# A one-layer vision transformer on 8 cores: tile 1's pixels in three transfers, and a new order of turns, expert matmuls and class sums

## The chip, the cores and the metric

The kernel runs on 8 cores of one Trainium2 chip. Each core computes 4 of the 32 images by itself; no core waits for another. The metric is the device time in microseconds of the slowest core.

## The reference

```python
h = einsum('bnc,ec->bne', patches(x), W_proj) + b_proj        # 64 patches of 768 numbers, D = 192
h = concatenate([cls_tok, h], axis=1)                         # 65 tokens for each image
h = h + attention(layernorm(h))                               # 12 heads of 64, causal, biases
h = h + ffn(layernorm(h))
...
def ffn(x2):                                                  # 8 experts and one shared expert
    scores = sigmoid(x2 @ gate_weight.T); s = scores + gate_bias
    # best 2 of 4 groups by their sum, then best 2 experts: idx
    w = scores[idx] / (sum(scores[idx]) + 1e-6)
    h1, h3 = einsum('td,eid->tei', x2, w1), einsum('td,eid->tei', x2, w3)
    y = einsum('tei,edi,te->td', silu(h1) * h3, w2, cw)       # cw holds w at idx, 0 elsewhere
    return y + silu(x2 @ sw1.T) * (x2 @ sw3.T) @ sw2.T
```

## The kernel before, in words

**Tiles.** A core's 256 patch tokens are two tiles of 128 tokens, tile 0 and tile 1 (`t`). The class token is a third, small path: before attention it is the same row for all images, and for the causal mask it attends to itself alone. All experts are computed for all tokens and weighted afterwards. D = 192 is cut into a part of 128 (names ending in `_a`) and one of 64 (`_d`); a `_d` matmul uses 64 rows of the array, and two of them (rows 0 to 63 and 64 to 127) are issued as a pair.

**What sets the order.** It is written out by hand: each engine has one list of instructions and runs it in that order, and semaphores (`wait_ge`, `then_inc`) order the engines against one another. An engine that waits holds up everything behind it in its list.

**Loads.** All big loads go through SP's queue (L186 to L201): three transfers of the patch weights with tile 0's pixels (`pix0`, 320 KB each, two of the six chunks of 128 pixel values), two of tile 1's pixels (`pix1`, 192 KB each, three chunks), then `wqk` in two halves of 588 KB (`d_qk`), `wv`, `wo`, `wffn` in three, `w2`. From the second half of `wqk` on, SP waits for an earlier pixel transfer before each.

**The front.** `embed(t, chunks)` (L305) is six matmuls for each tile, one for each chunk; each fp32 matmul shows as two records in the trace. The PE list (L534 to L555) embeds tile 0, then tile 1 (L551, L553), then turns tile 0 with `turn_tile` (L323; two transposes, "parts", by `turn`, L321), then does the queries and keys of tile 0: `queries_and_keys_a` (L338 from `x_a`, L346 from `xs_a`) and `_d` (L355, L357). The other engines: when a tile is embedded, VectorE takes its mean and variance (`deviation`, L741 to L747), GpSimd the inverse root (L222), VectorE writes the normalised `xn` in two parts (L752, L753), PE turns them, ScalarE copies the first part to `x_a` (L620), and VectorE subtracts the class token's column: `xs_d` (L761) and `xs_a` (L764). VectorE's list has tile 1's `BN_STATS` (L741) ahead of tile 0's `xs_d` and `xs_a`, because `shifted_tokens(0)` is called from within `deviation(1, ...)` (L887).

**The middle.** Scores, softmax, values, `attend`, and `project(t)` (L467), all led by PE.

**The expert part.** PE (L581 to L614): `project(1)`, the turn of tile 0's second normalisation, two small turns of the class token (L585), then experts. `FFN` (L159) numbers eight pieces of work n: n = 0 is three experts on tile 0 and the class token, n = 1 the same three on tile 1, n = 2 to 7 are one expert each on all 257 columns. For each n there are the `_a` matmuls (`hidden_a`, L503), the `_d` matmuls (`hidden_d`, L513), then ScalarE's silu (L672) and VectorE's product (L857), counted by `f_prod`. The pieces share four pairs of PSUM banks, so from n = 4 on `hidden_a(n)` waits until n - 3 products are done (L497). The gate is three small matmul pairs (`gate_a`, L480; `gate_d`, L485: g = 0 and 1 for the tiles, 2 for the class token); from it ScalarE takes an exponential (L715) and VectorE routes (16 short steps, L837 to L851, with products 0 and 1 called after steps 8 and 15).

**The end.** `down` (L526) multiplies by `w2`, two matmuls for each of nine experts; VectorE adds the eighteen results to `y_out` (L868, L871), and after the sixteenth the class token's (L923). The class token's own sum of nine rows is made on GpSimd (L283 to L296, `hidc` and `ysum`), and a matmul with ones adds over the partitions (`class_down`, L532).

Of the kernel before, what the change touches and what calls it, by code (L numbers as in the profile page):

```python
# [8 lines left out]
ALU = mybir.AluOpType  # L9
# [3 lines left out]
P = 128  # L13
# [7 lines left out]
def vit_tower(nc, first, second, rows, rows_b, w_qk, w_v, w_o, w_ffn, w_2, out):  # L21
# [25 lines left out]
    with ExitStack() as ctx:  # L47
# [9 lines left out]
        def bank(n):  # L57
# [92 lines left out]
        f_done, f_silu, f_prod, ysum_done, y_done, y_added, yc_done, yc_kept = (sem(n) for n in (  # L150
            "f_done", "f_silu", "f_prod", "ysum_done", "y_done", "y_added", "yc_done", "yc_kept"))
# [33 lines left out]
        def _(sp):  # L185
            for n in range(3):  # L186
                sp.dma_start(pix0[:, 2 * n:2 * n + 2, :], first[n]).then_inc(d_pix0[n], 16)
            for n in range(2):
                sp.dma_start(pix1[:, 3 * n:3 * n + 3, :], second[n]).then_inc(d_pix1[n], 16)

            sp.dma_start(wqk[:, 0, :], w_qk[0]).then_inc(d_qk[0], 16)
            sp.wait_ge(d_pix0[1], 16)
            sp.dma_start(wqk[:, 1, :], w_qk[1]).then_inc(d_qk[1], 16)
# [4 lines left out]
            sp.wait_ge(d_pix1[1], 16)  # L198
# [13 lines left out]
        def _(pool):  # L212
# [30 lines left out]
            pool.wait_ge(d_qk[0], 16)  # L243
# [33 lines left out]

            pool.wait_ge(d_w2, 16)
            for c0, prod in ((0, 1), (3, 5), (6, 8)):
                c1 = c0 + 3  # L280
                pool.wait_ge(f_prod, prod)
                if c0 == 0:
                    nc.gpsimd.tensor_copy(hidc[:, 0:1], hid[:, 0:1, CLS])  # L283
                    pool.wait_ge(gate_step, NGS)
                r0 = max(c0, 1)
                step(nc.gpsimd.tensor_tensor(hidc[:, r0:c1], hid[:, r0:c1, CLS], g_w[:, 2, r0 - 1:c1 - 1], ALU.mult))
                step(nc.gpsimd.tensor_tensor(ysum[:, c0:c1], w2[:, c0:c1],
                                             hidc[:, c0:c1].unsqueeze(2).to_broadcast([P, 3, D]), ALU.mult))
                if c0 == 3:
                    step(nc.gpsimd.tensor_tensor(ysum[:, 0:3], ysum[:, 0:3], ysum[:, 3:6], ALU.add))  # L290
                    step(nc.gpsimd.tensor_tensor(ysum[:, 0], ysum[:, 0], ysum[:, 1], ALU.add))
                    step(nc.gpsimd.tensor_tensor(ysum[:, 0], ysum[:, 0], ysum[:, 2], ALU.add))
                elif c0 == 6:
                    step(nc.gpsimd.tensor_tensor(ysum[:, 6], ysum[:, 6], ysum[:, 7], ALU.add))
                    step(nc.gpsimd.tensor_tensor(ysum[:, 6], ysum[:, 6], ysum[:, 8], ALU.add))
                    nc.gpsimd.tensor_tensor(ysum[:, 0], ysum[:, 0], ysum[:, 6], ALU.add).then_inc(ysum_done, 1)  # L296

        @block.tensor
        def _(pe):
# [705 lines left out]
```

## Time and profile before

| what | us |
|---|---|
| time, median of 3 runs | 65.92 (65.86 to 66.25) |
| time of the profiled execution | 65.45 |
| its span on the slowest core, core 1 | 63.7 |
| spans of all eight cores | 62.5 to 63.7 |

| engine, core 1 | busy us | share |
|---|---|---|
| PE (TensorE matmul) | 58.9 | 93% |
| VectorE | 34.6 | 54% |
| GpSimd | 23.2 | 36% |
| ScalarE | 21.3 | 34% |

The span runs from a core's first instruction to its last; the time of the execution has about 1.75 us around it. The granted TensorE clock is at its full level on all cores. A busy PE is one with a matmul in flight: matmuls overlap, so its share does not say that the array is at its peak.

### The profile page before, as it was taken

The numbers are of one execution on the slowest core, as the hardware profiler recorded it, in microseconds if no ns is written. First come the engines' busy times: TensorE is split into PE (matmuls) and PEld (weight loads), VectorE is DVE, ScalarE is ACT, GpSimd is POOL, SyncE is SP. The second block draws the span as 40 slices with busy tenths as digits, with TensorE's granted clock in tenths as the row PEclk, the third lists the DMA queues.
The fourth block names the chain that finished last, engine by engine and source line by source line (L and its number), as shares of the span: only waits on it lengthen the run. The fifth ranks groups of instructions, "written<-read, shape, count | busy, mean of one in ns | idle before, by whom it ended". The sixth has DMA issues, their size and how long they took to land.

```text
span 63.7 us, 1488 instructions; the slowest of 8 cores (62.5 to 63.7 us)
## 1 busy us (share of the span) xinstructions
PE 58.9 (93%) x573; PEld 46.5 (73%) x573; DVE 34.6 (54%) x111; ACT 21.3 (34%) x61; POOL 23.2 (36%) x54
## 2 busy tenths in 40 slices
PE   5999999799999999999999798999999999999920
PEld 1359667699879897564698796899867787899900
DVE  0044104854165568589765937310598900999950
ACT  0700002226595495839390401010860702400000
POOL 5437003060001999940003031500001599988200
PEclk9999999999999999999999999999999999999999
DMA  0597999999999852000000000000000000000003
GB/s 0 168 258 196 267 295 285 301 342 321 336 364 305 320 213 80 4 0 5 10 0 0 5 0 0 0 10 0 0 0 0 0 0 0 0 5 0 0 20 106
DMA packets 2187, 6.71 MB, mean 105 GB/s; under 512 B 250, under 2 KB 772, under 8 KB 2180
## 3 DMA queue, kind: packets, MB, share of 16 engines
q1 hardware_dynamic: 2168, 6.61, 33.4%
q8 instruction: 4, 0.07, 0.4%
q14 instruction: 3, 0.02, 0.1%
q10 hardware_dynamic: 12, 0.00, 0.0%
HBM read 6.42 MB, written 0.20 MB: 104 GB/s over the span
## 4 chain that ended last, share of the span: by engine, by line
PE 61%; DMA 13%; DVE 10%; issue 6%; SPq 3%; ACT 2%; DVEq 1%
DMA pix<-second 13%; PE pair L503 11%; PE pair L467 7%; PE pair L355 5%; PE pair L338 5%; PE pair L513 5%; PE pair L366 4%; PE pair L346 4%; DVE y_out L871 4%; PE pair L321 4%; DVE hid L857 3%; PE pair L373 3%; PE pair L450 2%; PE pair L421 2%; PE pair L308 2%
## 5 line engine op out<-in xcount | busy, mean ns | idle before, releaser
L503 PE MATMUL pair<-x_a,wffn 128*128 128x257 f32 (+2 forms) x48 | 9.2, 338 | 0.4 <-ACT x_a L711 0.3
L503 PEld LDWEIGHTS pair<-x_a,wffn 128*128 128x128 f32 x48 | 7.1, 190 | 1.8 <-DVE hid L857 0.8
L526 PE MATMUL pair<-w,hid 128*128 128x192 f32 x36 | 6.3, 329 | 0.0
L222 POOL TENSOR_TENSOR mv<-mv,power 128x1 f32<-128x1 f32 x4 | 2.2, 550 | 10.8 <-DVE mv L747 10.8
L526 PEld LDWEIGHTS pair<-w,hid 128*128 128x128 f32 x36 | 5.8, 190 | 0.3 <-issue 0.3
L302 PE MATMUL pair<-const-bfloat16-1.0 128*128 128x512 bf16 x13 | 5.0, 551 | 0.8 <-PEq L994 0.8
L308 PEld LDWEIGHTS pair<-pix 128*128 128x128 f32 x24 | 4.5, 213 | 1.6 <-DMA pix<-first 1.1
L308 PE MATMUL pair<-pix 128*128 128x192 f32 x24 | 5.3, 363 | 0.1
L513 PE MATMUL pair<-x_d,wffn 64*128 64x257 f32 (+2 forms) x48 | 5.4, 344 | 0.0
L871 DVE SCALAR_TENSOR_TENSOR y_out<-pair,g_w,y_out 128x192 f32<-128x192 f32 x16 | 5.4, 408 | 0.0
L857 DVE TENSOR_TENSOR hid<-pair,silu 128x257 f32<-128x257 f32 (+2 forms) x8 | 3.5, 454 | 3.1 <-ACT silu L672 3.0
L636 ACT ACTIVATE q<-pair,wqk 128x128 f32<-128x128 f32 x12 | 3.5, 365 | 4.6 <-PE pair L357 4.6
L672 ACT ACTIVATE silu<-pair 128x257 f32<-128x257 f32 (+2 forms) x8 | 3.2, 406 | 5.3 <-PE pair L513 5.1
L513 PEld LDWEIGHTS pair<-x_d,wffn 64*128 64x128 f32 x48 | 4.0, 186 | 0.9 <-issue 0.7
L467 PE MATMUL pair<-wo,z 128*128 128x192 f32 x24 | 4.3, 329 | 0.4 <-ACT z L663 0.4
L467 PEld LDWEIGHTS pair<-wo,z 128*128 128x128 f32 x24 | 3.8, 190 | 0.5 <-ACT z L663 0.5
L338 PE MATMUL pair<-x_a,wqk 128*128 128x128 f32 x24 | 3.6, 286 | 0.3 <-ACT x_a L620 0.3
L222 POOL TENSOR_TENSOR c_mv<-c_mv,power 4x1 f32<-4x1 f32 x2 | 1.1, 540 | 7.8 <-DVE c_mv L731 7.8
L355 PE MATMUL pair<-x_d,wqk 64*128 64x128 f32 x24 | 3.7, 289 | 0.0
L357 PE MATMUL pair<-xs_d,wqk 64*128 64x128 f32 x24 | 3.7, 289 | 0.0
L302 PEld LDWEIGHTS pair<-const-bfloat16-1.0 128*128 128x128 bf16 x13 | 1.5, 126 | 3.0 <-issue 2.7
L770 DVE TENSOR_REDUCE smax<-pair 128x6 f32<-128x390 f32 x4 | 2.2, 561 | 2.5 <-PE pair L421 2.5
(140 smaller groups left out, 109.9 us busy)
## 6 DMA issues: line engine op xcount, KB each, us to landing
wffn<-w_ffn SPq DMA_DIRECT2D x3, 576.0 KB, 11.7
wqk<-w_qk SPq DMA_DIRECT2D x2, 588.0 KB, 8.5
pix<-first SPq DMA_DIRECT2D x3, 320.0 KB, 5.3
w<-w SPq DMA_DIRECT2D x1, 864.0 KB, 14.0
wv<-w_v SPq DMA_DIRECT2D x1, 576.0 KB, 8.6
wo<-w_o SPq DMA_DIRECT2D x1, 576.0 KB, 9.6
pix<-second SPq DMA_DIRECT2D x2, 192.0 KB, 7.5
out<-y_out SPq DMA_DIRECT2D x2, 96.0 KB
```

Of the source, the lines that this page charges most:

```text
L302: pe.matmul(dst[:, 0:columns], warm, nc.const_aps.tensor(1.0, [P, columns], BF16), start=True, stop=True)
L308: mm = pe.matmul(bank(t)[:, 0:D], x, pix0[:, c, 0:D], start=(t == 0 and c == 0), stop=(c == KC - 1))
L338: pe.matmul(bank(b)[:, j * P:(j + 1) * P], wqk[:, half, j * P:(j + 1) * P], x_a[:, t, :], start=(j == 0), stop=False, skip_group_check=True)
L355: pe.matmul(bank(b)[:, j * P:(j + 1) * P], wqk[0:DR, half, c], x_d[:, t, :], start=False, stop=True, skip_group_check=True)
L357: mm = pe.matmul(bank(b + 1)[:, j * P:(j + 1) * P], wqk[DR:P, half, c], xs_d[DR:P, t, :], start=False, stop=True, skip_group_check=True)
L467: mm = pe.matmul(bank(2 + t)[:, 0:D], z[:, j, t, :], wo[:, j, :], start=(j == 0), stop=(j == HP - 1))
L503: pe.matmul(bank(b + m)[:, i * width:(i + 1) * width], wffn[:, g, w:w + P], x2_a[:, x0:x0 + width], start=(i == 0), stop=False, skip_group ...
L513: mm = pe.matmul(bank(b + m)[:, i * width:(i + 1) * width], wffn[rows, g, w:w + P], x2_d[rows, x0:x0 + width], start=False, stop=True, ski ...
L526: mm = pe.matmul(down_bank(c, t)[:, 0:D], hid[:, c, tile_columns(t)], w2[:, c, :], start=True, stop=True)
L636: ins = nc.scalar.activation(q[:, jj, t * P:(t + 1) * P], bank(4 + 2 * (n % 2))[:, j * P:(j + 1) * P], ACT.Identity, bias=bq[:, jj:jj + 1])
L857: nc.vector.tensor_tensor(hid[:, c0:c0 + count, x0:x0 + width], bank(b + 1)[:, 0:count * width].rearrange("p (e c) -> p e c", c=width), si ...
L871: ins = nc.vector.scalar_tensor_tensor(out=y_out[:, t, :], in0=src, scalar=g_w[:, t, c - 1:c], in1=y_out[:, t, :], op0=ALU.mult, op1=ALU.add)
```

## The change

Six edits, all in the lists of instructions and in how two inputs are cut:

- `pix1` comes in three transfers of two chunks (128 KB) in place of two of three.
- `wqk`'s first half comes in two transfers: 768 columns for the `_a` matmuls, then, after a wait for the first pixels, 408 columns for the `_d` matmuls and the biases, with a semaphore of its own.
- PE embeds tile 1's chunk 5 between the two parts of tile 0's first turn.
- The class token's two turns go ahead of `project(1)`; the turn of tile 1's second normalisation goes ahead of `gate_a(2)`.
- `gate_d(1)` follows `gate_a(1)` at once (on 128 rows, the lower weights being zero); the experts go in the groups 1 to 3 and 4 to 7 in place of 1, 2 to 4 and 5 to 7.
- Four of the class token's nine rows (experts 5 to 8) are multiplied on ScalarE, and GpSimd's sum is taken in smaller steps.

```diff
-            for n in range(2):
-                sp.dma_start(pix1[:, 3 * n:3 * n + 3, :], second[n]).then_inc(d_pix1[n], 16)
-            sp.dma_start(wqk[:, 0, :], w_qk[0]).then_inc(d_qk[0], 16)
+            for n in range(3):
+                sp.dma_start(pix1[:, 2 * n:2 * n + 2, :], second[n]).then_inc(d_pix1[n], 16)
+            sp.dma_start(wqk[:, 0, 0:2 * HF], w_qk0_a).then_inc(d_qk[0], 16)
+            sp.wait_ge(d_pix0[0], 16)
+            sp.dma_start(wqk[:, 0, 2 * HF:], w_qk0_d).then_inc(d_qk0_d, 16)
...
-            def turn_tile(t, xn, normal, first_bank, done):
+            def turn_tile(t, xn, normal, first_bank, done, between=None):
                 for part in range(2):
+                    if part == 1 and between is not None:
+                        between()
                     pe.wait_ge(normal, 2 * t + part + 1)
...
+                rows = P if g == 1 else DR
...
             pe.wait_ge(d_pix1[0], 16)
-            embed(1, (0, 1, 2))
+            embed(1, (0, 1))
             pe.wait_ge(d_pix1[1], 16)
-            embed(1, (3, 4, 5))
-            turn_tile(0, xn1, xn1_done, 2, x1_turned)
+            embed(1, (2, 3))
+            pe.wait_ge(d_pix1[2], 16)
+            embed(1, (4,))
+            turn_tile(0, xn1, xn1_done, 2, x1_turned, lambda: embed(1, (5,)))
...
             attend(1)
-            project(1)
-            turn_tile(0, xn2, xn2_done, 0, x2_turned)
+            pe.wait_ge(pt_kept, 4)
             pe.wait_ge(c_step, 11)
             for part in range(2):
                 pe.transpose(bank(part)[:, P:P + IMG], c_xn2[:, part * P:(part + 1) * P], ident[0:IMG, 0:IMG]
                              ).then_inc(x2_turned, 1)
+            project(1)
+            turn_tile(0, xn2, xn2_done, 0, x2_turned)
             pe.wait_ge(x2_act, 1)
             hidden_a(0)
             gate_a(0)
+            turn_tile(1, xn2, xn2_done, 4, x2_turned)
             gate_a(2)
-            turn_tile(1, xn2, xn2_done, 4, x2_turned)
...
             gate_a(1)
-            hidden_a(1)
             pe.wait_ge(x2_dve, 2)
             gate_d(1)
-            hidden_d(1)
-            for n in (2, 3, 4):
+            for n in (1, 2, 3):
                 hidden_a(n)
-            for n in (2, 3, 4):
+            for n in (1, 2, 3):
                 hidden_d(n)
-            for n in (5, 6, 7):
+            for n in (4, 5, 6, 7):
                 hidden_a(n)
-            for n in (5, 6, 7):
+            for n in (4, 5, 6, 7):
                 hidden_d(n)
...
+            act.wait_ge(d_w2, 16)
+            for c in range(5, NE):
+                act.wait_ge(hidc_set, 1 if c < 7 else 2)
+                nc.scalar.activation(ysum[:, c], w2[:, c], ACT.Copy, scale=hidc[:, c:c + 1]).then_inc(yc_rows, 1)
```

On PE at the end of the embedding, the list of before reads as follows (`pix` are the chunks of the patches, the row ahead of them keeps the array busy, `xn` is the two parts of tile 0's turn, then the queries and keys):

```order
L302 MATMUL pair<-const-bfloat16-1.0 128x512 x4
L308 MATMUL pair<-pix 128x192 x8
L321 MATMUL pair<-ident,xn 128x128 x2
L338 MATMUL pair<-x_a,wqk 128x128 x3
L346 MATMUL pair<-xs_a,wqk 128x128 x3
```

The same place after the change:

```order
L325 MATMUL pair<-pix 128x192 x7
L338 MATMUL pair<-ident,xn 128x128
L325 MATMUL pair<-pix 128x192
L338 MATMUL pair<-ident,xn 128x128
L357 MATMUL pair<-x_a,wqk 128x128 x3
L365 MATMUL pair<-xs_a,wqk 128x128 x3
```

The last chunk of tile 1 now stands behind the first part of tile 0's turn, and the second part behind that chunk.

On PE from the first turn of the second normalisation to the last expert, before (`c_xn` is the class token, `wqk` the gate's weights, `cxb` the class token for the gate, `x_a,wffn` and `x_d,wffn` the experts' two parts):

```order
L321 MATMUL pair<-ident,xn 128x128 x2
L480 MATMUL pair<-wqk,cxb 128x8
L485 MATMUL pair<-wqk,x_d 128x8
L513 MATMUL pair<-x_d,wffn 128x129 x6
L480 MATMUL pair<-wqk,x_a 128x8
L503 MATMUL pair<-x_a,wffn 128x128 x6
L485 MATMUL pair<-wqk,x_d 128x8
L513 MATMUL pair<-x_d,wffn 128x128 x6
L503 MATMUL pair<-x_a,wffn 128x257 x6
L513 MATMUL pair<-x_d,wffn 128x257 x6
L503 MATMUL pair<-x_a,wffn 128x257 x6
L513 MATMUL pair<-x_d,wffn 128x257 x6
```

And after:

```order
L338 MATMUL pair<-ident,xn 128x128 x2
L501 MATMUL pair<-wqk,cxb 128x8
L508 MATMUL pair<-wqk,x_d 128x8
L536 MATMUL pair<-x_d,wffn 128x129 x6
L501 MATMUL pair<-wqk,x_a 128x8
L508 MATMUL pair<-wqk,x_d 128x8
L526 MATMUL pair<-x_a,wffn 128x128 x6
L526 MATMUL pair<-x_a,wffn 128x257 x4
L536 MATMUL pair<-x_d,wffn 128x128 x6
L536 MATMUL pair<-x_d,wffn 128x257 x4
L526 MATMUL pair<-x_a,wffn 128x257 x8
L536 MATMUL pair<-x_d,wffn 128x257 x8
```

The last small gate pair (`wqk,x_d`) stands ahead of the experts on tile 1, and PE goes from `_a` to `_d` matmuls and back one time less.

## Rows read from the trace of the kernel before

**Rows 1.** Spans and granted clock of two cores.

```profile
core 1: 63.7 us, clock 0.999
...
core 3: 63.4 us, clock 1.000
```

**Rows 2.** The chain that ended last, front: start us, us, what.

```profile
2.58 8.00 DMA pix<-second
```

**Rows 3.** Timeline of core 1, front: start us, us, engine, line, operation, [idle before, releaser].

```profile
8.59 0.33 SPq L195 DMA_DIRECT2D wv<-w_v  x1
9.11 0.47 SPq L197 DMA_DIRECT2D wo<-w_o  x1
...
11.09 0.35 DVE L752 TENSOR_SCALAR xn<-h,mv 128x128 f32<-128x128 f32 x1 [0.75 <-POOL mv L222]
...
11.91 0.36 DVE L741 BATCH_NORM_STATS2 stats<-pair 128x6 f32<-128x192 f32 x1 [0.21 <-PE pair L308]
...
12.20 0.35 DVE L761 TENSOR_SCALAR xs_d<-pair,ccol 128x128 f32<-128x128 f32 x1
...
12.39 0.74 PEld L338 LDWEIGHTS pair<-x_a,wqk 128*128 128x128 f32 x6 [0.51 <-DMA wqk<-w_qk]
...
12.46 0.28 DVE L764 TENSOR_SCALAR xs_a<-x_a,ccol 128x128 f32<-128x128 f32 x1
...
13.06 0.75 PEld L346 LDWEIGHTS pair<-xs_a,wqk 128*128 128x128 f32 x6
```

**Rows 4.** Timeline of core 2, front.

```profile
8.49 2.76 PE L308 MATMUL pair<-pix 128*128 128x192 f32 x16
...
10.86 0.34 DVE L752 TENSOR_SCALAR xn<-h,mv 128x128 f32<-128x128 f32 x1 [0.75 <-POOL mv L222]
...
11.26 0.39 PEld L321 LDWEIGHTS pair<-ident,xn 128*128 128x128 f32 x2 [0.30 <-DVE xn L752]
...
12.67 0.75 PEld L346 LDWEIGHTS pair<-xs_a,wqk 128*128 128x128 f32 x6
```

**Rows 5.** Timeline of core 1, turns of the second normalisation.

```profile
38.74 0.27 ACT L711 COPY x_a<-pair 128x129 f32<-128x129 f32 x1 [2.56 <-PE pair L585]
...
40.45 0.34 DVE L753 TENSOR_SCALAR xn<-h,mv 128x128 f32<-128x128 f32 x1
...
40.88 0.29 PEld L321 LDWEIGHTS pair<-ident,xn 128*128 128x128 f32 x2
...
41.33 0.29 PEld L485 LDWEIGHTS pair<-wqk,x_d 64*128 64x128 f32 x2 [0.17 <-issue]
```

**Rows 6.** Timeline of PE's matmuls alone, core 1, expert part.

```profile
42.65 0.39 PE L480 MATMUL pair<-wqk,x_a 128*128 128x8 f32 x2
42.89 1.58 PE L503 MATMUL pair<-x_a,wffn 128*128 128x128 f32 x12
44.40 0.27 PE L485 MATMUL pair<-wqk,x_d 64*128 64x8 f32 x1
...
45.49 3.20 PE L503 MATMUL pair<-x_a,wffn 128*128 128x257 f32 x12
48.62 1.57 PE L513 MATMUL pair<-x_d,wffn 64*128 64x257 f32 x12
50.12 2.87 PE L503 MATMUL pair<-x_a,wffn 128*128 128x257 f32 x12
52.91 1.57 PE L513 MATMUL pair<-x_d,wffn 64*128 64x257 f32 x12
```

**Rows 7.** Timeline of core 1, all engines, from expert piece 4 to the class output.

```profile
47.55 0.73 PEld L503 LDWEIGHTS pair<-x_a,wffn 128*128 128x128 f32 x4 [0.47 <-DVE hid L857]
...
54.08 1.30 DVE L857 TENSOR_TENSOR hid<-pair,silu 128x257 f32<-128x257 f32 x3 [3.00 <-ACT silu L672]
...
58.70 0.59 POOL L296 TENSOR_TENSOR ysum<-ysum 128x192 f32<-128x192 f32 x1
...
60.37 0.34 DVE L923 TENSOR_TENSOR c_out<-pair,c_h 4x192 f32<-4x192 f32 x1
```

More of the change, by code:

```diff
@@ L18, with vit_tower @@
 SUM_EPS = 1e-06
-def vit_tower(nc, first, second, rows, rows_b, w_qk, w_v, w_o, w_ffn, w_2, out):
+def vit_tower(nc, first, second, rows, rows_b, w_qk0_a, w_qk0_d, w_qk1, w_v, w_o, w_ffn, w_2, out):
     D = out.shape[1]
@@ L128, in vit_tower @@
         d_pix0 = [sem(f"d_pix0_{n}") for n in range(3)]
-        d_pix1 = [sem(f"d_pix1_{n}") for n in range(2)]
+        d_pix1 = [sem(f"d_pix1_{n}") for n in range(3)]
         d_qk = [sem(f"d_qk{n}") for n in range(2)]
+        d_qk0_d = sem("d_qk0_d")
         d_ffn = [sem(f"d_ffn{n}") for n in range(3)]
@@ new lines, in class_hidden, with class_rows, add_rows @@
+            def class_hidden(c0, c1, prod):
+                pool.wait_ge(f_prod, prod)
+                return nc.gpsimd.tensor_tensor(hidc[:, c0:c1], hid[:, c0:c1, CLS], g_w[:, 2, c0 - 1:c1 - 1], ALU.mult)
+            def class_rows(c0, c1):
+                step(nc.gpsimd.tensor_tensor(ysum[:, c0:c1], w2[:, c0:c1],
+                                             hidc[:, c0:c1].unsqueeze(2).to_broadcast([P, c1 - c0, D]), ALU.mult))
+            def add_rows(to, c, count=1):
+                return nc.gpsimd.tensor_tensor(ysum[:, to:to + count], ysum[:, to:to + count], ysum[:, c:c + count],
+                                               ALU.add)
@@ new lines, in _ @@
+            pool.wait_ge(d_w2, 16)
+            pool.wait_ge(f_prod, 1)
+            nc.gpsimd.tensor_copy(hidc[:, 0:1], hid[:, 0:1, CLS])
+            pool.wait_ge(gate_step, NGS)
+            step(class_hidden(1, 3, 1))
+            class_rows(0, 3)
+            step(class_hidden(3, 5, 4))
+            class_rows(3, 5)
+            step(add_rows(0, 3, 2))
+            step(add_rows(0, 1))
+            step(add_rows(0, 2))
+            class_hidden(5, 7, 6).then_inc(hidc_set, 1)
+            pool.wait_ge(yc_rows, 2)
@@ L298, in _ @@
+            step(add_rows(0, 5))
+            class_hidden(7, NE, 8).then_inc(hidc_set, 1)
+            step(add_rows(0, 6))
+            pool.wait_ge(yc_rows, 3)
+            step(add_rows(0, 7))
+            pool.wait_ge(yc_rows, 4)
+            add_rows(0, 8).then_inc(ysum_done, 1)
         @block.tensor
@@ L483, in gate_d @@
             def gate_d(g):
-                d = x2_d[0:DR, tile_columns(g)] if g < 2 else cxb[0:DR, 1, :]
-                mm = pe.matmul(bank(2)[:, g * NR:(g + 1) * NR], d, gate_w[0:DR, 1, :], start=False, stop=True,
+                rows = P if g == 1 else DR
+                d = x2_d[0:rows, tile_columns(g)] if g < 2 else cxb[0:rows, 1, :]
+                mm = pe.matmul(bank(2)[:, g * NR:(g + 1) * NR], d, gate_w[0:rows, 1, :], start=False, stop=True,
                                skip_group_check=True)
@@ L958 @@
     first = np.concatenate([w_proj, xt[:, :, :, 0]], 3).reshape(cores, 128, 3, -1).transpose(0, 2, 1, 3)
-    second = xt[:, :, :, 1].reshape(cores, 128, 2, -1).transpose(0, 2, 1, 3)
+    second = xt[:, :, :, 1].reshape(cores, 128, 3, -1).transpose(0, 2, 1, 3)
     w_q, w_k, w_v = (heads_last(w) for w in (L0_attn_W_Q, L0_attn_W_K, L0_attn_W_V))
@@ L979 @@
                            np.broadcast_to(np.asarray(L0_ffn_gate_bias), (128, 8))], 1)
+    qk0 = np.concatenate([both(w_q[:, :half], w_k[:, :half]), b_heads], 1)
     arrays = {
@@ L984 @@
         "rows_b": np.stack([np.asarray(L0_tok_b_proj), np.asarray(L0_attn_b_O)]),
-        "w_qk": np.stack([np.concatenate([both(w_q[:, :half], w_k[:, :half]), b_heads], 1),
-                          np.concatenate([both(w_q[:, half:], w_k[:, half:]), gate], 1)]),
+        "w_qk0_a": qk0[:, :2 * half],
+        "w_qk0_d": qk0[:, 2 * half:],
+        "w_qk1": np.concatenate([both(w_q[:, half:], w_k[:, half:]), gate], 1),
         "w_v": both(w_v[:, :half], w_v[:, half:]),
```

30 lines of the change are left out of this document (7 added, 23 removed).

## The prediction

> **What bounds the kernel now.** I read the spans of the cores first, then the chain that ended last, then the timelines of the stretches that the change touches. The spans differ by about a microsecond, and core 1 is the slowest [rows 1]. From the first queries on, all cores run the same list, and the chain names no load any more, so I take it that a core's span is set by when its front is done, and that the slowest front decides.
>
> On core 1 the front's chain starts with tile 1's pixels: the transfer ends 2.58 + 8.00 = 10.58 [rows 2]. Three chunks of tile 1 follow, then the turn of tile 0, `x_a`, and the queries' weights are taken up at 12.39 [rows 3]. That row names the load of `wqk` as the releaser, so an earlier `x_a` alone would bring nothing; with the first half of `wqk` cut in two, the part needed here is 384 KB in place of 588 KB and no longer stands in the way. The next step, L346, needs `xs_a`: it starts at 13.06 on core 1 [rows 3].
>
> Core 2 shows the other kind of front. Its eight remaining chunks run without a gap (16 records in 2.76 us, ended 11.25), and the turn waits for the first part of `xn`, which ends at 10.86 + 0.34 = 11.20 [rows 4]. Here the pixels are not late; the normalisation is.
>
> In the expert part the bound is PE until the last products, then VectorE: products, eighteen additions, the class output at 60.37 [rows 7].
>
> **The change part by part: the front.** The pixels come in more and smaller pieces, the bytes are the same, and the last piece is waited for as before. I keep its landing at 10.58 on core 1.
>
> What moves is the order on PE: first part of the turn, chunk 5, second part. The first part can go when `xn` is there: on core 2 0.06 us behind it, at 11.26 [rows 4], on core 1 (11.09 + 0.35 = 11.44, [rows 3]) at 11.50. Core 1 has only chunk 4 to do between the pixels and then, two records of 0.16 us or so (2.76 us for 16 records, [rows 4]), so the turn waits for `xn` on both cores.
>
> Chunk 5 now waits with it, and behind chunk 5 waits VectorE: tile 1's `BN_STATS` needs it, and tile 0's `xs_d` and `xs_a` stand behind `BN_STATS` in VectorE's list. Counted from the start of the turn: 0.19 to the first record of chunk 5 (half of the 0.39 that two turns take, [rows 4]), 0.16 to the second, some 0.33 until that one is done (the 2.76 us less fifteen times 0.16), 0.04 to `BN_STATS`; together 0.72. From `BN_STATS` to `xs_d` it is 12.20 - 11.91 = 0.29, to `xs_a` 0.26 more, its length 0.28 [rows 3], and about 0.05 to PE: 1.60 in all. L346 then starts at 11.26 + 1.60 = 12.86 on core 2, where it was 12.67 [rows 4]: 0.19 later. On core 1 it starts at 11.50 + 1.60 = 13.10, where it was 13.06 [rows 3]: 0.04 later. So the early first turn lets L338 start earlier, and L346 takes it back, because `xs_a` is now what comes last. Tile 1's own statistics come later too (by about 0.3 on core 2), but its turn stands behind all of tile 0's queries and keys, which are about as much later.
>
> Core 3, 0.3 us ahead of core 1 [rows 1], is not overtaken even if it loses the 0.19, so this execution's front costs 0.04. Bounds: where no core's pixels are late, the cost is 0.19. Where they are later still than here, so that the new order is bound by them, L346 comes 10.58 + 0.04 + 0.43 + 1.60 = 12.65 at core 1's landing in place of 13.06, a gain of 0.41 (0.43: the chunk's two records, with a restart of 0.1). I take a cost of 0.05, the value of the slowest core, which decides, and keep -0.41 and +0.19.
>
> **The class token's turns and the turns ahead of the experts.** `x_a` of tile 0 waits for the small class turns (38.74, releaser L585, [rows 5]). Ahead of `project(1)` they fall into a wait of PE for `z`, and the copy comes about 0.25 us earlier. But I give nothing for it: the second part of tile 1's turn needs `xn` of 40.45 + 0.34 = 40.79 [rows 5], which hangs on `project(1)` and VectorE, neither of which moves. That part goes at 40.85, then two records of `gate_a(2)` (0.22), then 0.2 for the change from 128 to 64 rows, of which the row at 41.33 shows 0.17 as idle [rows 5]: 41.37 at the earliest, where it is 41.33 now. A cost of 0.04; between 0 and 0.1. The gain is spent waiting for `xn`.
>
> **The groups of experts.** Counted from `gate_a(1)` at 42.65, the products end at 54.08 + 1.30 = 55.38 [rows 6, 7], 12.73 us later. The prices, start to start [rows 6]: a gate pair 0.24 (42.65 to 42.89); `_a` of piece 1 1.51; `gate_d(1)` with `_d` of piece 1 1.09, so 0.86 without the gate pair; `_a` of pieces 5 to 7 2.79 (50.12 to 52.91), and of piece 4 alone 1.07 (47.55 to 48.62, [rows 6, 7]), so 0.86 for a piece and 0.21 for the way into the next kind; `_d` of three pieces 1.50, of which I put 0.43 to a piece (half of 0.86, two matmuls at a time) and 0.21 to the way out. The stretch from 45.49 to 48.62 is 3.13 where three pieces cost 2.79: 0.34 is the wait for product 0 at 47.55 [rows 6, 7], which goes, since the gate and with it product 0 come some 1.5 us earlier and piece 4 about 0.6 later.
>
> After: two gate pairs 0.48; `_a` of 1 to 3 1.51 + 2 x 0.86 = 3.23; `_d` of 1 to 3 0.86 + 2 x 0.43 = 1.72; `_a` of 4 to 7 4 x 0.86 + 0.21 = 3.65; together 9.08. From the start of the last `_d` block to the first of its products it is 54.08 - 52.91 = 1.17 [rows 6, 7], and there are four products now: 1.30 + 0.43 = 1.73. Sum 9.08 + 1.17 + 1.73 = 11.98, against 12.73: 0.75 less. By parts: the wait 0.34, one change of kind and back 0.42, piece 4's `_d` moved behind the last `_a` 0.43, less one more product 0.43. With the 0.04 of the turns the products end 0.71 earlier. The other waits have room: product 3 must be done before piece 7 starts, some 8 us behind the gate, and comes a microsecond before. Bounds: 0.34 less if product 0 or 1 is still waited for, 0.1 more if the restarts around the waits go too: 0.37 to 0.81.
>
> **The class token's sum.** It is off the path, but not by much: GpSimd's last addition ends at 59.29, and its result is used at 60.37 [rows 7]. Were it left as it is, nothing of the 0.71 would reach the end. Now, behind the last product (54.67) GpSimd has one small product and at most three additions of 0.59 and 0.08 between: 2.3 us, and with the rows before them (products 4 to 6, two ScalarE rows) I get 58.1. Needed is 59.29 - 0.71 = 58.58 or a little later. A row on ScalarE has no row of its own here; 0.27 is a copy of 129 columns [rows 5], so 0.27 to 0.6 for 192, and at 0.6 each the sum is still in time, as two of the four run beside GpSimd's additions. Cost 0.
>
> **The sum.** -0.71 + 0.05 = -0.66 on the profiled execution's own 65.45: 64.79. The median of the runs, 65.92, lies 0.47 above it; with the same difference 65.26. As the front's cost is 0.19 where no core has late pixels, I lean to the upper side and give 65.3.
>
> **A rule that speaks against the cut.** One edit adds a transfer to the pixels. L195 and L197, each issued when a pixel transfer has landed, stand 0.52 us apart [rows 3]: that is the price of 192 KB behind another transfer. The Trainium skill (DMA: Bandwidth & Descriptors, the parts on the anatomy of a DMA and on measured bandwidth) gives a fixed cost of about 2.0 us for each transfer, most of it for the confirmed write, and advises 1 MiB or more; its figures are for the software queue. If that were paid one after another here, a third transfer would land the pixels 2 us later by the page's figure, and the kernel would be about 1 us slower. The 0.52 is below the fixed cost alone, so here it is paid side by side.
>
> **The rivals.** *The pixels are what comes last.* In another execution the slowest core's pixels land late against its normalisation. For: core 1 has it already in part. Against: core 2 does not, and a late first load delays both. Then the front gains up to 0.41: 65.92 - 0.71 - 0.41 = 64.80.
>
> *The expert part's gain stays inside.* A row on ScalarE is dear, or GpSimd's sum ends as late as before; then VectorE waits at the class output, and the time is 65.92 + 0.05, about 66.0. It decides when the sum ends later than about 58.6. If only the wait for product 0 stays, 65.92 - 0.37 + 0.05 = 65.6.
>
> *The third transfer lands a gap later (slower).* From 9.11 to 10.58 the second of the transfers took 1.47 us [rows 2, 3]. If a third adds another such gap on the slowest core, its pixels land at 12.05, L346 goes at 12.05 + 0.04 + 0.43 + 1.60 = 14.12, 1.06 later, and the time is 65.92 + 1.06 - 0.71 = 66.27. It decides from a landing 0.45 us later than now, where pixels pass `xn`, and makes the kernel slower from 1.2 us later. For: transfers on this queue end unevenly. Against: the bytes are the same.
>
> **How the numbers follow.** Forecast 0.62, from -0.4 to -0.8 us, 65.1 to 65.5; late pixels 0.17; gain held inside 0.12; slower 0.09. A measurement of this kernel can tell about 1%, 0.66 us, and the forecast lies on that edge. Faster by over 1%: 0.45 of the forecast (0.28) and nearly all of the late pixels (0.16), 0.44. Slower by over 1%: 0.05, the worse half of the last rival. Within 1%: 0.51. The range 64.7 to 66.0 leaves out the far ends of the second and the last rival.
>
> **What would show each step.** The turn of tile 0 ahead of the last chunk on all cores, L338 earlier on core 1 but L346 no earlier, with `BN_STATS` of tile 1 next to 12.2. No releaser `wqk` at L338. At the second turns, `x_a` near 38.5, `gate_d(0)` no earlier than before. No idle time ahead of piece 4, three `_d` blocks from tile 0's on, products in a run of four that ends some 12.0 us behind `gate_a(1)`. GpSimd's last addition before 58.5. I am wrong if L346 comes a quarter microsecond earlier or later than before against its own pixels, or if VectorE waits in its last 6 us.

## The result, and the profile after

| what | before | after |
|---|---|---|
| median of 14 runs each, us | 65.81 (65.26 to 67.20) | 64.97 (64.72 to 65.40) |
| ratio after / before, 95% interval | | 0.9879 (0.9855 to 0.9903) |
| profiled execution, us | 65.45 | 65.09 |
| its slowest core, span | core 1, 63.7 | core 3, 63.3 |
| spans of all eight cores | 62.5 to 63.7 | 61.9 to 63.3 |

The kernel became faster by 1.2%, 0.84 us, with the interval from 1.0 to 1.5%. The forecast was 0.66 us less and 65.3 us, with "within 1%" a little likelier than "faster by over 1%": the time lies inside the range of 64.7 to 66.0 but below the forecast's own band of 65.1 to 65.5, and the likelier class was the wrong one. The ratios here and below are of fast runs alone, and the 67.20 is a run in the chip's slower state, so a ratio is not exactly the quotient of two medians.

The spans of two cores after, to read with [rows 1]:

```profile
core 1: 62.9 us, clock 0.996
...
core 3: 63.3 us, clock 1.000
```

The slowest core is another one, so the front must be read on two cores. The timeline of core 1 after, front (start us, us, engine, line, operation, [idle before, releaser]), to read with [rows 3]:

```profile
11.18 0.35 DVE L780 TENSOR_SCALAR xn<-h,mv 128x128 f32<-128x128 f32 x1 [0.75 <-POOL mv L225]
...
11.58 0.33 PE L338 MATMUL pair<-ident,xn 128*128 128x128 f32 x1 [0.33 <-DVE xn L780]
11.74 0.49 PE L325 MATMUL pair<-pix 128*128 128x192 f32 x2
...
12.07 0.27 PE L338 MATMUL pair<-ident,xn 128*128 128x128 f32 x1
12.27 0.36 DVE L769 BATCH_NORM_STATS2 stats<-pair 128x6 f32<-128x192 f32 x1 [0.49 <-PE pair L325]
12.32 0.74 PEld L357 LDWEIGHTS pair<-x_a,wqk 128*128 128x128 f32 x6 [0.27 <-issue]
...
12.80 0.28 DVE L792 TENSOR_SCALAR xs_a<-x_a,ccol 128x128 f32<-128x128 f32 x1
...
13.13 0.74 PEld L365 LDWEIGHTS pair<-xs_a,wqk 128*128 128x128 f32 x6
```

On this core the front went in the order that was forecast. The first part of the turn (L338) stands ahead of chunk 5 (L325, two records), the second behind it, and the turn waits for `xn`, not for pixels. `BN_STATS` of tile 1 starts at 12.27, and `xs_a` stands behind it. The keys (L365, line 346 of before) start at 13.13, 1.60 behind the end of `xn` at 11.53. Before it was 13.06, 1.62 behind `xn`, of which late pixels were a part; on cores where no pixel was late before it was 1.47 (11.20 to 12.67, [rows 4]).

The same view of core 3 after:

```profile
10.59 0.35 DVE L780 TENSOR_SCALAR xn<-h,mv 128x128 f32<-128x128 f32 x1 [0.75 <-POOL mv L225]
...
12.58 0.74 PEld L357 LDWEIGHTS pair<-x_a,wqk 128*128 128x128 f32 x6 [1.11 <-DMA wqk<-w_qk_a]
...
13.24 0.75 PEld L365 LDWEIGHTS pair<-xs_a,wqk 128*128 128x128 f32 x6
...
15.41 0.74 PEld L357 LDWEIGHTS pair<-x_a,wqk 128*128 128x128 f32 x6 [0.23 <-DMA wqk<-w_qk]
```

Its `xn` is 0.59 us ahead of core 1's, and yet it ends last. Its first queries wait for the first part of `wqk`, which landed at 3.58 + 8.96 = 12.54 in the chain of waits below, and its second queries wait for the second half. Of the 1.11 us of idle time 0.84 are that wait: core 1, which waits for no load, shows 0.27 at the same place.

The chain that ended last, of the kernel after (core 3; start us, us, what):

```profile
3.58 8.96 DMA wqk<-w_qk_a
...
43.59 3.18 PE pair L526 x20
46.76 1.74 PE pair L536 x20
48.50 3.66 PE pair L526 x16
52.16 0.66 PE pair L536 x4
```

Where a pixel transfer stood in the chain of before [rows 2], there is now the load of `wqk`.

The second turns on core 1, timeline after, to read with [rows 5]:

```profile
38.55 0.27 ACT L735 COPY x_a<-pair 128x129 f32<-128x129 f32 x1 [2.30 <-PE pair L338]
...
40.52 0.34 DVE L781 TENSOR_SCALAR xn<-h,mv 128x128 f32<-128x128 f32 x1
...
40.66 0.58 PE L338 MATMUL pair<-ident,xn 128*128 128x128 f32 x2
...
41.08 0.29 PE L501 MATMUL pair<-wqk,cxb 128*128 128x8 f32 x2
41.30 0.39 PE L508 MATMUL pair<-wqk,x_d 64*128 64x8 f32 x2
```

And the experts and the end on core 1, from the timelines of PE's matmuls and of all engines after, to read with [rows 6, 7]:

```profile
42.61 0.39 PE L501 MATMUL pair<-wqk,x_a 128*128 128x8 f32 x2
42.85 0.37 PE L508 MATMUL pair<-wqk,x_d 128*128 128x8 f32 x2
43.08 3.32 PE L526 MATMUL pair<-x_a,wffn 128*128 128x128 f32 x20
46.33 1.81 PE L536 MATMUL pair<-x_d,wffn 64*128 64x128 f32 x20
48.06 3.73 PE L526 MATMUL pair<-x_a,wffn 128*128 128x257 f32 x16
51.73 2.00 PE L536 MATMUL pair<-x_d,wffn 64*128 64x257 f32 x16
...
52.90 1.73 DVE L885 TENSOR_TENSOR hid<-pair,silu 128x257 f32<-128x257 f32 x4 [3.62 <-ACT silu L696]
...
55.88 1.95 POOL L291 TENSOR_TENSOR ysum<-ysum 128x192 f32<-128x192 f32 x3
...
59.62 0.33 DVE L951 TENSOR_TENSOR c_out<-pair,c_h 4x192 f32<-4x192 f32 x1
```

Each block starts where the one before it ends, and no idle time waits for a product any more. The last product ends at 52.90 + 1.73 = 54.63, 12.02 behind `gate_a(1)` at 42.61; before it was 12.73. GpSimd's last addition ends at 55.88 + 1.95 = 57.83, and the class output waits for nothing.

**Three distances tell the rest**, read from these views on all eight cores of each profiled execution:

| distance, us | before | after |
|---|---|---|
| front: end of `xn` to the first keys | 1.46 to 1.48 on five cores; 1.62, 1.63, 1.67 on cores 1, 6, 5 | 1.60 to 1.62 on six; 1.67, 2.30 on cores 2, 3 |
| middle: first keys to `gate_a(1)` | 29.59 or 29.60 on all | 29.48 on four; 29.67, 29.73, 29.80, 29.84 on cores 2, 3, 5, 6 |
| experts: `gate_a(1)` to the first addition to `y_out` | 12.64 or 12.65 on all | 11.92 or 11.93 on all |

The experts give 0.72 and the middle 0.11 where nothing is waited for: together 0.83, which is the whole difference of the medians. If that is all, the front comes to about nothing over the executions, though in the profiled one it cost its slowest core more.

### The profile page after: what moved, and what is told of

Same layout as the page of the kernel before. It is cut to its first block, busy times and chain, and to the rows that moved or that the text cites. A ratio compares the mean times of both kernels' runs of the same rounds, so it can differ in the third digit from the quotient of the medians.

```text
span 63.3 us, 1502 instructions; the slowest of 8 cores (61.9 to 63.3 us)
## 1 busy us (share of the span) xinstructions
PE 58.3 (92%) x573; PEld 46.4 (73%) x573; DVE 34.8 (55%) x111; ACT 23.0 (36%) x65; POOL 22.2 (35%) x55
## 4 chain that ended last, share of the span: by engine, by line
PE 60%; DMA 14%; DVE 10%; issue 5%; SPq 4%; POOL 1%; ACT 1%; DVEq 1%
DMA wqk<-w_qk_a 14%; PE pair L526 11%; PE pair L488 7%; PE pair L357 6%; PE pair L376 5%; PE pair L536 5%; PE pair L387 4%; PE pair L365 4%; DVE y_out L899 4%; PE pair L338 4%; PE pair L471 3%; DVE hid L885 3%; PE pair L394 3%; PE pair L442 2%; SPq L190 2%
## 5 line engine op out<-in xcount | busy, mean ns | idle before, releaser
L526 PE MATMUL pair<-x_a,wffn 128*128 128x257 f32 (+2 forms) x48 | 8.7, 334 | 0.2 <-ACT x_a L735 0.2
L325 PE MATMUL pair<-pix 128*128 128x192 f32 x24 | 5.4, 361 | 0.1
L325 PEld LDWEIGHTS pair<-pix 128*128 128x128 f32 x24 | 4.5, 213 | 1.2 <-DMA pix<-first 0.5
L291 POOL TENSOR_TENSOR ysum<-ysum 128x192 f32<-128x192 f32 (+1 forms) x7 | 4.5, 649 | 1.4 <-ACT ysum L747 1.0
L536 PE MATMUL pair<-x_d,wffn 64*128 64x257 f32 (+2 forms) x48 | 4.9, 339 | 0.0
L357 PEld LDWEIGHTS pair<-x_a,wqk 128*128 128x128 f32 x24 | 3.0, 190 | 1.6 <-DMA wqk<-w_qk_a 1.1
```

Source lines behind the costliest of these rows:

```text
L291: return nc.gpsimd.tensor_tensor(ysum[:, to:to + count], ysum[:, to:to + count], ysum[:, c:c + count], ALU.add)
L325: mm = pe.matmul(bank(t)[:, 0:D], x, pix0[:, c, 0:D], start=(t == 0 and c == 0), stop=(c == KC - 1))
L357: pe.matmul(bank(b)[:, j * P:(j + 1) * P], wqk[:, half, j * P:(j + 1) * P], x_a[:, t, :], start=(j == 0), stop=False, skip_group_check=True)
L526: pe.matmul(bank(b + m)[:, i * width:(i + 1) * width], wffn[:, g, w:w + P], x2_a[:, x0:x0 + width], start=(i == 0), stop=False, skip_group ...
L536: mm = pe.matmul(bank(b + m)[:, i * width:(i + 1) * width], wffn[rows, g, w:w + P], x2_d[rows, x0:x0 + width], start=False, stop=True, ski ...
```

## The experiments

Theory A: the groups of experts give the 0.72, the turns the 0.1, and the front nothing, since what its cuts of `wqk` and of the pixels save is taken back by chunk 5 standing ahead of `BN_STATS`. Rival B: the front gives a part, and the experts' gain is partly lost at the end. All kernels are the changed one with one part put back or altered, but for `e2_front_alone`, which puts back all but the front, and `f2_changed_again`, which is the changed one. The ratio is to the kernel before on the same chip; the runs e1 to e4, e5 to e8 and f1 to f4 were on one chip each.

| run | ratio | 95% interval |
|---|---|---|
| `e1_front_old` | 0.9873 | 0.9833 to 0.9914 |
| `e2_front_alone` | 1.0001 | 0.9970 to 1.0033 |
| `e3_turn_behind` | 0.9819 | 0.9767 to 0.9870 |
| `e4_wqk_whole` | 0.9896 | 0.9850 to 0.9941 |
| `e5_groups_old` | 0.9957 | 0.9926 to 0.9988 |
| `e6_class_sum_old` | 1.0214 | 1.0158 to 1.0269 |
| `e7_turns_old` | 0.9868 | 0.9832 to 0.9903 |
| `e8_behind_wqk_whole` | 0.9884 | 0.9836 to 0.9933 |
| `f1_behind_again` | 0.9819 | 0.9791 to 0.9846 |
| `f2_changed_again` | 0.9856 | 0.9825 to 0.9887 |
| `f3_behind_pix_two` | 0.9844 | 0.9814 to 0.9873 |
| `f4_xs_ahead` | 0.9855 | 0.9825 to 0.9884 |

### The front put back, and the front alone

`e1_front_old` puts back both cuts and the order of the first turn; `e2_front_alone` keeps these three and puts back the rest.

```diff
-            embed(1, (4,))
-            turn_tile(0, xn1, xn1_done, 2, x1_turned, lambda: embed(1, (5,)))
+            embed(1, (3, 4, 5))
+            turn_tile(0, xn1, xn1_done, 2, x1_turned)
...
-            sp.dma_start(wqk[:, 0, 0:2 * HF], w_qk0_a).then_inc(d_qk[0], 16)
+            sp.dma_start(wqk[:, 0, :], w_qk[0]).then_inc(d_qk[0], 16)
...
```

> The changed kernel with its front put back: two pixel transfers, wqk's first half whole, tile 0's turn behind all of tile 1's chunks. Theory (the gain is all in the expert part: 0.72 us from gate_a(1) to the first addition and 0.11 us ahead of it, and the front costs): 0.83 to 1.0 us faster than before, the same or up to 0.2 us faster than the changed kernel; L346 starts 1.46 us behind tile 0's first xn on cores whose pixels are not late. Rival (the front gives a part of the gain): 0.2 to 0.5 us slower than the changed kernel.

> The kernel before with the change's front alone: three pixel transfers, wqk's first half in two, tile 0's first turn ahead of tile 1's last chunk. Theory: between no change and 0.2 us slower than before; L346 starts 1.61 us behind tile 0's first xn on every core whose loads are there, and the second half of wqk is waited for on some cores. Rival (the front gives a part of the gain): 0.2 to 0.4 us faster than before.

Without the front's edits the kernel keeps the whole gain (0.9873 beside 0.9879), and the front alone gives none (1.0001). The experts' distance is 11.93 on all cores of the first and 12.64 or 12.65 on those of the second. That is theory A. But the front of `e1_front_old` shows that the cut of `wqk` saves something: its distance is 1.46 or 1.47 on three cores only, and 1.79 to 2.13 on the others, on one of them (core 1) for late pixels and on four for the load of `wqk`. The waits of its slowest core, core 5 (engine, line, waited for: us in total, times, longest):

```profile
PEld pair L354 <- DMA wqk<-w_qk: 1.0, 1, 1.0
```

The whole half of `wqk` is what its first queries wait for (about 0.35 of the idle time is there without a late load too, as core 6 shows). In turn its middle is 29.48 or 29.49 on seven cores and 29.56 on one: with `wqk` in two halves no core waited for the second.

### The first turn behind all chunks, twice, and the changed kernel again

`e3_turn_behind` and `f1_behind_again` are one kernel: both cuts stay, chunk 5 goes ahead of the turn. `f2_changed_again` is the changed kernel, run beside `f1_behind_again` on one chip.

```diff
-            embed(1, (4,))
-            turn_tile(0, xn1, xn1_done, 2, x1_turned, lambda: embed(1, (5,)))
+            embed(1, (4, 5))
+            turn_tile(0, xn1, xn1_done, 2, x1_turned)
```

> The changed kernel with tile 0's turn behind all of tile 1's chunks; the transfers stay as changed. Theory (xs_a stands behind chunk 5 and BN_STATS): L346 1.46 us behind xn where the pixels are in time, 0.15 us earlier than in the changed kernel, and the time 0 to 0.15 us shorter. Rival (the early turn pays on the core that decides): 0.1 to 0.4 us slower than the changed kernel.

> The version with the turn behind all chunks and both cuts, once more beside the changed kernel. Theory (the early turn costs every core 0.15 us and pays nothing; the cuts pay): 0.1 to 0.5 us faster than the changed kernel of this call, L346 1.46 us behind xn on nearly all cores. Rival (the first run's 0.98 was the draw of the chip): within 0.1 us of the changed kernel.

> The changed kernel itself, as the mark for the other runs of this call: 0.7 to 0.9 us faster than before; L346 1.61 us behind xn on the cores that wait for no load.

The timeline of core 2, the slowest of `e3_turn_behind`, front:

```profile
11.76 0.35 DVE L780 TENSOR_SCALAR xn<-h,mv 128x128 f32<-128x128 f32 x1 [0.75 <-POOL mv L225]
...
12.28 0.36 DVE L769 BATCH_NORM_STATS2 stats<-pair 128x6 f32<-128x192 f32 x1
...
13.13 0.28 DVE L792 TENSOR_SCALAR xs_a<-x_a,ccol 128x128 f32<-128x128 f32 x1
...
13.57 0.53 PEld L365 LDWEIGHTS pair<-xs_a,wqk 128*128 128x128 f32 x4
```

`BN_STATS` now runs right behind `xn`, without the 0.49 of idle time that core 1 of the changed kernel shows before it, and the keys start 13.57 - 12.11 = 1.46 behind `xn`. It is 1.46 to 1.48 on all eight cores, and on six of eight in the second run of this kernel. So the new place of the turn costs 0.15 us wherever no pixel is late. In time the kernel came out at 0.9819 in both runs; the changed one at 0.9879 and 0.9856. Beside each other on one chip the medians are 64.84 and 65.07 us, and the intervals overlap: 0.2 us is likely, but by these runs not certain.

`e3_turn_behind` differs from `e1_front_old` by the two cuts alone, on one chip: 0.9819 beside 0.9873, 0.35 us for the cuts, again with intervals that overlap. So the front's nothing is most likely a gain by the cuts and a loss by the early turn that cancel.

### Each cut taken away

`e4_wqk_whole` is the changed kernel with the first half of `wqk` whole; `e8_behind_wqk_whole` the same with the turn behind all chunks; `f3_behind_pix_two` has the turn behind and the pixels in two transfers, with `wqk` cut. Of their edits only the two lines of `f3_behind_pix_two` on the transfers are shown; the waits that go with them change too.

```diff
-            for n in range(3):
-                sp.dma_start(pix1[:, 2 * n:2 * n + 2, :], second[n]).then_inc(d_pix1[n], 16)
+            for n in range(2):
+                sp.dma_start(pix1[:, 3 * n:3 * n + 3, :], second[n]).then_inc(d_pix1[n], 16)
```

> The changed kernel with the first half of wqk in one transfer of 588 KB. Theory (the cut gives the first queries nothing, and the added packets and the later issue make the loads behind it later): first half landed as early as the changed kernel's first part within 0.3 us, second half 0.3 to 0.9 us earlier than in the changed kernel, time the same within 0.15 us. Rival (the cut brings the first queries forward): L338 waits for wqk on more cores, 0.2 to 0.4 us slower than the changed kernel.

> The turn behind all chunks and the pixels in three transfers, but wqk's first half whole. Theory (the cut of wqk makes the room that the version with the turn behind the chunks uses): L338 waits for wqk on some of the cores, 0.2 to 0.5 us slower than that version. Rival (the cut of the pixels does it): the same as that version within 0.15 us, L346 1.46 us behind xn on all cores.

> The turn behind all chunks, wqk's first half in two, but the pixels in two transfers. Theory (the cut of wqk is what pays): as the version with both cuts within 0.15 us. Rival (the cut of the pixels pays too): some cores embed tile 1 late, L346 over 1.5 us behind xn there, 0.15 to 0.4 us slower.

Core 0 of `e4_wqk_whole`, timeline, front:

```profile
10.38 0.35 DVE L775 TENSOR_SCALAR xn<-h,mv 128x128 f32<-128x128 f32 x1 [0.75 <-POOL mv L222]
...
12.21 0.74 PEld L354 LDWEIGHTS pair<-x_a,wqk 128*128 128x128 f32 x6 [0.95 <-DMA wqk<-w_qk]
12.87 0.75 PEld L362 LDWEIGHTS pair<-xs_a,wqk 128*128 128x128 f32 x6
```

With `wqk` whole the keys start 2.14 behind `xn` here, 1.76 on core 7, 1.60 to 1.64 on the others; with the turn behind it is 1.46 or 1.47 on four cores and 1.76 to 2.17 on the other four. So the expectation that the first queries have no use for the cut fell: it removes a wait on some cores of each execution. With the pixels in two, core 1 has 2.10 and core 5 1.71, and on core 1 PE waits 0.60 for tile 1's first transfer; five cores have 1.46 or 1.47. Each cut alone leaves two to four cores of eight waiting, by 0.15 to 0.7, and one such core can be the one that sets the time. In time, `e8_behind_wqk_whole` (0.9884) and `f3_behind_pix_two` (0.9844) lie 0.43 and 0.17 us above the 0.9819 of the kernel with both cuts, though each interval reaches that of `e3_turn_behind`; `e4_wqk_whole` (0.9896) has the early turn and goes with the changed kernel's 0.9879, from which it is not told apart.

### `xs_a` ahead of `BN_STATS`

VectorE takes `shifted_tokens(0)` ahead of tile 1's deviation, the rest as changed.

```diff
-            deviation(1, bank(1)[:, 0:D], mv1, stats1, ln1, 0, lambda: shifted_tokens(0))
+            shifted_tokens(0)
+            deviation(1, bank(1)[:, 0:D], mv1, stats1, ln1, 0)
```

> The changed kernel with VectorE taking tile 0's xs_d and xs_a ahead of tile 1's BN_STATS. Theory (xs_a is last because it stands behind chunk 5's BN_STATS): L346 1.46 to 1.50 us behind xn in place of 1.61. Rival (the second part of the turn, behind chunk 5, is what makes xs_a late): 1.58 to 1.62 still. The time within 0.15 us of the changed kernel either way, as tile 1's statistics come later.

Core 5, the slowest, timeline:

```profile
11.26 0.35 DVE L780 TENSOR_SCALAR xn<-h,mv 128x128 f32<-128x128 f32 x1 [0.75 <-POOL mv L225]
...
12.57 0.35 DVE L789 TENSOR_SCALAR xs_d<-pair,ccol 128x128 f32<-128x128 f32 x1 [0.71 <-PE pair L338]
12.84 0.28 DVE L792 TENSOR_SCALAR xs_a<-x_a,ccol 128x128 f32<-128x128 f32 x1
...
13.03 0.36 DVE L769 BATCH_NORM_STATS2 stats<-pair 128x6 f32<-128x192 f32 x1
13.17 0.74 PEld L365 LDWEIGHTS pair<-xs_a,wqk 128*128 128x128 f32 x6
```

The keys start 1.56 behind `xn`: between the 1.46 and the 1.61 that the two theories gave. VectorE now waits for the turn's second part (0.71, L338) and not for chunk 5. So of the 0.15 only 0.05 is `BN_STATS`; the other 0.10 is that second part, which stands behind chunk 5 on PE. And the middle grows to 29.75 to 29.95, ahead of the second queries, which need tile 1's turn. Tile 1's statistics start at 13.03, 1.42 behind `xn`, where core 1 of the changed kernel has 0.74. So 0.27 or more is given back for 0.05; the time, 0.9855, does not tell this from the changed kernel.

### Groups, turns and class sum put back, one at a time

`e5_groups_old` has the experts in the groups of before, with `gate_d(1)` behind `hidden_a(1)`:

```diff
-            gate_d(1)
-            for n in (1, 2, 3):
+            hidden_a(1)
+            gate_d(1)
+            hidden_d(1)
+            for n in (2, 3, 4):
                 hidden_a(n)
...
```

`e7_turns_old` puts the class token's turns behind `project(1)`, and the turn of tile 1 behind `gate_a(2)`:

```diff
+            gate_a(2)
             turn_tile(1, xn2, xn2_done, 4, x2_turned)
-            gate_a(2)
...
```

`e6_class_sum_old` gives the class token's whole sum back to GpSimd, in the steps of before (ScalarE's part is shown):

```diff
-            act.wait_ge(d_w2, 16)
-            for c in range(5, NE):
-                act.wait_ge(hidc_set, 1 if c < 7 else 2)
-                nc.scalar.activation(ysum[:, c], w2[:, c], ACT.Copy, scale=hidc[:, c:c + 1]).then_inc(yc_rows, 1)
```

> The changed kernel with the experts grouped as before (1, then 2 to 4, then 5 to 7, gate_d(1) behind the experts of piece 1). Theory (the groups carry the expert part's gain): 12.6 us again from gate_a(1) to the first addition, 0.6 to 0.8 us slower than the changed kernel, about the time of before. Rival (the gain comes from the shorter class sum or the turns): 0.3 us slower than the changed kernel at most.

> The changed kernel with the class token's nine rows and their sum on GpSimd alone, as before. Theory (the sum's second batch now waits for piece 4, whose product stands in the last group): GpSimd's sum ends about 2 us later than the additions need it, VectorE waits ahead of the class output, 1.5 to 2.5 us slower than the changed kernel, so slower than before. Rival (the sum has room): within 0.2 us of the changed kernel.

> The changed kernel with the class token's turns behind project(1) and tile 1's second turn behind gate_a(2), as before. Theory (the earlier x_a is spent waiting for xn of tile 1): gate_a(1) 0.1 us later against L346, the time 0.0 to 0.15 us longer than the changed kernel. Rival (the copy's 0.25 us counts in full): 0.2 to 0.3 us longer.

With the old groups the experts' distance is 12.64 to 12.66 on every core, that of before, and the gain shrinks to 0.43%, 0.28 us. That is 0.5 us slower than the changed kernel's 0.9879 on another chip, a little short of the 0.6 to 0.8 expected; the interval, 0.1 to 0.5 us of gain, leaves room for the 0.11 of the middle alone. With the old turns the experts keep their 11.93, and the middle is 29.57 or 29.58 where nothing is waited for, 0.10 more than after; the time, 0.9868, does not tell this from the changed kernel.

The old class sum makes the kernel slower than before, by 2.1%. Core 7, the slowest, timeline of the end:

```profile
53.84 0.19 POOL L290 TENSOR_TENSOR hidc<-hid,g_w 128x3 f32<-128x3 f32 x1 [3.49 <-DVE hid L868]
...
58.16 0.20 POOL L290 TENSOR_TENSOR hidc<-hid,g_w 128x3 f32<-128x3 f32 x1
...
60.99 0.59 POOL L300 TENSOR_TENSOR ysum<-ysum 128x192 f32<-128x192 f32 x1
61.63 0.59 PE L542 MATMUL pair<-ysum,ones 128*128 128x192 f32 x2 [2.13 <-POOL ysum L300]
62.26 0.35 DVE L934 TENSOR_TENSOR c_out<-pair,c_h 4x192 f32<-4x192 f32 x1 [2.19 <-PE pair L542]
```

VectorE's last steps wait 2.19 us. GpSimd has waited 3.49 for products that now come in one run of four, and only then begins six of the nine rows, so that its sum ends at 61.58. The experts' distance is 11.93 on all cores here too, and all of it and more is lost behind it.

## Why the prediction was right and where it failed

**The groups of experts: right, to 0.04.** The blocks after measure 43.08 - 42.61 = 0.47 (forecast 0.48), 3.25 (3.23), 1.73 (1.72), 3.67 (3.65); from the last block to its first product it is 52.90 - 51.73 = 1.17 (1.17), the four products take 1.73 (1.73). The sum is 12.02, forecast 11.98, on cores with 12.73 before: -0.71 where -0.75 was priced. `e5_groups_old` shows that it is this edit and nothing else. The edit holds the earlier gate and the groups together; how the 0.71 divides between them is priced from rows, and no run shows it.

**The turns: the mechanism right, the size wrong.** The term read "a cost of 0.04; between 0 and 0.1", and it is a gain of 0.11. As forecast, `x_a` comes 0.26 earlier against the first keys (25.42 behind them, 25.68 before) and this brings nothing: `xn` ends at 40.86, 27.73 behind the first keys, as before (40.79 - 13.06, [rows 3, 5]). What was mis-sized is the way from there to `gate_d(0)`: 0.58 forecast, 0.44 measured (41.30 - 40.86), where it was 0.54. The price held 0.2 for the change from 128 to 64 rows. Before, 0.17 of idle time stands at `gate_d(0)` [rows 5]; with the small `gate_a(2)` in front, the row at 41.30 has no idle time, and the two kinds start 0.22 apart, as two gate pairs do. `e7_turns_old` puts the 0.10 back.

**The front: the order right, the loads wrong.** The keys were to start 1.60 behind the turn, 1.66 behind `xn`; it is 1.60 to 1.62 on six cores of eight, and `BN_STATS` at 12.27 was where it was to be. So the price of the new order is 0.15 where nothing was late before (forecast 0.19), and on core 1 nothing (1.60 for 1.62, forecast 0.04 more). The step that failed is that the part of `wqk` needed at the first queries "no longer stands in the way", and with it the assumption of the first part that from the first queries on no load is waited for. On core 3 the first queries lost 0.84 us to that part, and the keys came 2.30 behind `xn` in place of 1.60; on four cores the second queries waited for the second half. I took the smaller size for an earlier landing on every core. The row at 12.39 [rows 3], from which the step was drawn, was misread too. The timeline of core 1 before, at the same place:

```profile
12.01 0.27 ACT L620 COPY x_a<-pair 128x128 f32<-128x128 f32 x1 [1.72 <-PE pair L321]
...
12.42 0.91 PE L338 MATMUL pair<-x_a,wqk 128*128 128x128 f32 x6 [0.34 <-ACT x_a L620]
```

The copy to `x_a` ends at 12.28, and the matmul's own row names it as the releaser; by its semaphore that half of `wqk` had landed at 12.21. So on this core `x_a` bound the first queries, and an earlier one would have brought up to 0.14 us (the queries start 0.04 behind a landing that binds, as on core 5); in that execution the load held them on cores 4 and 5 alone, by 0.06 us at most. The keys, in turn, stand 0.66 or 0.67 behind the first queries on all eight cores of before (13.06 - 12.39): the queries' own matmuls set them, and only the new order made `xs_a` last (0.81 on core 1 after). `e1_front_old`, `e4_wqk_whole` and `e8_behind_wqk_whole` show cores that the cut would have helped, 12 of 24; core 3 after and core 6 of `f2_changed_again` (1.95 behind `xn`, its first queries idle for 0.77 until that part landed) show that it does not always suffice.

**The class sum: right in kind, too small in price.** Cost 0 held: the sum ended at 57.83, forecast 58.1. What was said of leaving it alone, that nothing of the gain would reach the end, was too mild: `e6_class_sum_old` is not level with the kernel before but 1.4 us above it (2.1% of 66.03 us), because the grouping itself makes the products late for the rows on GpSimd.

**The rivals.** Late pixels as what binds the slowest core: not after the change, where core 3, the slowest, waits for `wqk` and the turn of core 1 for `xn`. The measured 64.97 lies nearer to this rival's 64.80 than to 65.3, but not by its mechanism. The third transfer a gap later: no; over the cores of the changed kernel the last of the three landed at 9.03 to 10.52 us, where the last of two had landed at 8.90 to 10.58. With the pixels in three and the turn behind, no core waited for pixels at the turn in `e3_turn_behind` and core 2 did in `f1_behind_again`; with two, in `f3_behind_pix_two`, cores 1 and 5 came late. The Trainium skill (DMA: Bandwidth & Descriptors, the anatomy of a DMA) names a fixed cost of about 2.0 us for each transfer of the software queue; on SP's queue here it is not paid one after another: on core 1 after, the three landed at 8.91, 9.29 and 9.69 us.

**Why the time came out lower than forecast.** The sum was -0.71 + 0.05 = -0.66; by the runs it is -0.72 - 0.11 and nothing for the front, -0.83, and -0.84 was measured. Of the 0.33 between the forecast of 65.3 and 64.97, 0.18 is that sum, 0.11 the base (65.92 was the median of three runs, 65.81 is that of fourteen), and 0.04 the lean to the upper side. That the front's term came near, +0.05 for about nothing, is luck: I leaned up for fronts without late pixels (+0.19), and the waits that the cuts take from other cores, which the sum did not hold, most likely balance that.

**Still open:** why `wqk` lands late on some cores of some executions. What its cut does is a trade, by the landings in the traces of all profiled executions, ten with the first half cut and four with it whole. The part that the first queries need landed at 11.33 us on the mean with the cut and at 11.75 whole, and the second half, behind it, at 14.23 and at 13.78. The first queries started right behind that landing, by 0.04 us, on 13 of 80 cores with the cut and on 14 of 32 without; the second queries on 23 of 80 and on none of 32. So the cut takes waits from the first queries and gives some to the second; no run here moves the second half's transfer alone.

## What to carry to other kernels

Where matmuls on 128 and on 64 rows alternate, group them until a buffer or a last product stops you, and price each block from start to start: the block prices here forecast the new order to 0.04 us. A regrouping changes when results come out, so look at whoever consumes them off the critical path: here that alone was the difference between 1.2% faster and 2.1% slower. A load that is a releaser in one row stays a suspect after it is cut, on every core; whether it binds at all is seen by setting its landing beside the other thing that is waited for, as the row of the weights and that of the matmul can name different releasers. And a step moved ahead of a wait is worth nothing while another engine's list holds the same result behind the step that was moved back.

## What the runs showed of the hardware that was not expected

The compute part repeats to 0.01 us over cores and executions (11.92 to 11.94 from the gate to the first addition on all 88 cores with the new groups), while the landing of one load moves by up to two microseconds between cores of one execution (the first part of `wqk`, 10.60 to 12.54 us in the changed kernel's), and other cores are late in the next. One wait in the middle is for no load of the kernel: on core 0 of `f2_changed_again` the last of a row of equal matmuls starts 0.58 us behind its neighbour, timeline of PE:

```profile
24.34 0.27 PE L376 MATMUL pair<-x_d,wqk 64*128 64x128 f32 x1
...
24.92 0.37 PE L378 MATMUL pair<-xs_d,wqk 64*128 64x128 f32 x1 [0.31 <-issue]
```

The others of that row stand 0.11 apart, and the profile names no releaser. It makes that core the slowest of its execution (63.6 us). The same row is late on other cores too, by 0.62 on core 2 of `e8_behind_wqk_whole` (the slowest there) and by 0.35 on core 5 of `e4_wqk_whole`. What goes with it is in the traces' DMA records: each core takes a 16 KB packet of the kind `instruction` a little before this row. Measured against the place that the row has without a delay, that packet ended latest on 14 of the 112 cores of the fourteen profiled executions, and on all 14 the row is late, by 0.04 to 0.68 us; of the other 98 cores one is late, by 0.06. So a late piece of the program is the likely cause, argued from the records alone: no run here moves that packet.
